# One rounded maximum per query, products of two steps in a row, reciprocals spread by head, and maxima copied out by ScalarE

## The diff under test

One maximum per query: `neg_max` is rounded to the matmul's type as it is taken, the two splits on VectorE go, `max_rows` has 8 rows rather than 16, and one row of `q_stack` holds maxima against one row of ones. `scores` contracts 96 rows and `scores_t` 97, so no zeros are stored, loaded or set back, and POOL's memset of `rec_bc` goes.

The transpose of the maxima goes into the free quarter of bank 5, that of the second transposed score tile, between the two matmuls of `scores_t`; ScalarE copies it out after the exponentials of that step. The second `scores_t` matmul of the next step waits for that copy.

TensorE's loop does both halves of `times_v` in odd steps, with `scores_t` ahead of `scores` in even steps and behind it in odd ones. Load, store and spread of the sums stand on SP for all u, at other offsets, and the spread is four DMAs, one per head.

```diff
-        LOAD_SUMS = {n + (3 if u in BY_ACT else 2): u for u, n in after.items()}
-        RECIP = {n + (6 if u in BY_ACT else 5 + 2 * (u % 2)): u for u, n in after.items()}
-        STORE_RECS = {n + (8 if u in BY_ACT else 5 + 2 * (u % 2)): u for u, n in after.items()}
-        SPREAD = {n + (10 if u in BY_ACT else 7 + 2 * (u % 2)): u for u, n in after.items()}
-        DIVIDE = {n + (14 if u in BY_ACT else 10 + 3 * (u % 2)) + 2 * q: 2 * u + q
-                  for u, n in after.items() for q in range(2)}
+        LOAD_SUMS = {n + 3 - u % 2: u for u, n in after.items()}
+        RECIP = {n + 5 - u % 2: u for u, n in after.items()}
+        STORE_RECS = {n + 6 - u % 2: u for u, n in after.items()}
+        SPREAD = {n + 8 - u % 2: u for u, n in after.items()}
+        DIVIDE = {n + 11 - u % 2 + 2 * q: 2 * u + q for u, n in after.items() for q in range(2)}
...
-                eng.wait_ge(a_zero, 48)
+                eng.wait_ge(a_one, 16)
...
-                eng.dma_start(f32(q_stack[i][STACKED:P, :]), zero_scr).then_inc(a_ones[i], 16)
-                eng.dma_start(f32(k_stack[i][STACKED:P, :]), ones_scr).then_inc(a_ones[i], 16)
+                eng.dma_start(f32(k_stack[i][STACKED:STACKED + 1, :]), ones_scr).then_inc(a_ones[i], 16)
...
-                    eng.dma_start(f32(q_stack[i][STACKED:STACKED + MAXROWS, cols]),
-                                                        zero_scr[0:MAXROWS, cols]).then_inc(a_zeros[i][half], 16)
...
+                    for h in range(4):
+                        eng.dma_start(
+                            rec_bc[HEAD_DIM * h:HEAD_DIM * (h + 1), 1024 * half:1024 * (half + 1)],
+                            rec_scr[half, 4 * c + h:4 * c + h + 1, :].to_broadcast(
+                                [HEAD_DIM, SEQ // 2])).then_inc(a_bc[half], 16)
...
             def maxima_to_rows(c, s):
-
-                eng.wait_ge(m_low, c + 1)
-                nc.tensor.transpose(psum[0:2 * PAIRS, 2 * (s % 2), 3 * P:4 * P],
-                                              f32(max_split[:, c % 2, :]), ident[:, :]).then_inc(m_tr, 1)
+                h, half = divmod(c, 2)
+                eng.wait_ge(maxed, 4 * c + 4)
+                if s <= ST_LAG:
+                    eng.wait_ge(v_out, TILES)
+                    if c:
+                        eng.wait_ge(m_row, c)
+                else:
+                    eng.wait_ge(expd, 2 * (s - ST_LAG))
+                nc.tensor.transpose(psum[0:PAIRS, BANK_ST + 1, 3 * P:4 * P],
+                                    f32(neg_max[:, h % 2, PAIRS * half:PAIRS * (half + 1)]), ident[:, :]).then_inc(m_tr, 1)
...
+                    if e and n == 0:
+                        eng.wait_ge(m_row, 2)
+                    if e and n - 1 + ST_LAG in M_TR:
+                        eng.wait_ge(m_row, M_TR[n - 1 + ST_LAG] + 1)
+                    if e and n + ST_LAG in M_TR:
+                        maxima_to_rows(M_TR[n + ST_LAG], n + ST_LAG)
...
             for s in range(STEPS + PV_LAG + 1):
-                if 0 <= s - ST_LAG < STEPS:
+                n = s - PV_LAG
+                if n % 2 and 0 <= s - ST_LAG < STEPS:
                     scores_t(s - ST_LAG)
...
-                n = s - PV_LAG
-                if n > 0:
-                    times_v(n - 1 + n % 2, 1 - n % 2)
+                if n % 2 == 0 and 0 <= s - ST_LAG < STEPS:
+                    scores_t(s - ST_LAG)
+                if n > 0 and n % 2 == 0:
+                    for part in range(2):
+                        times_v(n - 1, part)
...
+            def evacuate_rows(c):
+                eng.wait_ge(m_tr, c + 1)
+                if c >= 2:
+                    eng.wait_ge(a_rows[c % 2], 16 * (c // 2))
+                nc.scalar.copy(max_rows[:, c % 2, :], psum[0:PAIRS, BANK_ST + 1, 3 * P:4 * P]).then_inc(m_row, 1)
...
                 if 0 <= s - ST_LAG < STEPS:
                     exponentials(s - ST_LAG)
+                if s in M_TR:
+                    evacuate_rows(M_TR[s])
...
-                if n in M_TR:
-                    eng.wait_ge(m_tr, M_TR[n] + 1)
```

More of the change, by code:

```diff
@@ L143, in build @@
         NWO = 5
-        zero_set, a_zero = steps("zero_set"), steps("a_zero")
+        a_one = steps("a_one")
         const_set, mask_set, ident_cast = steps("const_set"), steps("mask_set"), steps("ident_cast")
@@ L165, in build @@
         a_ones = [steps(f"a_ones{i}") for i in range(NSTACK)]
-        a_zeros = [[steps(f"a_zeros{i}{half}") for half in range(2)] for i in range(NSTACK)]
         a_rows = [steps(f"a_rows{i}") for i in range(2)]
@@ L575, in scores @@
                     eng.wait_ge(filled, h + 1)
[L576 removed]
+                    eng.wait_ge(a_ones[h % NSTACK], 16)
                 if j in (0, half_from(h) // (2 * P)):
@@ L670, in _ @@
                         eng.wait_ge(maxed, s - 1)
-                if s in M_TR:
+                if s in M_TR and s < ST_LAG:
                     maxima_to_rows(M_TR[s], s)
@@ L1023, in _ @@
                     for half in range(2):
-                        eng.wait_ge(a_bc[half], 16 * CHUNKS)
+                        eng.wait_ge(a_bc[half], 64 * CHUNKS)
                     for i in (2, 3):
```

132 lines of the change are left out of this document (33 added, 99 removed).

## The program it belongs to

```
q = rmsnorm(q, q_norm_w); k = rmsnorm(k, k_norm_w)     # then rope on both
mask = (q_idx >= k_idx) & (q_idx - k_idx <= WINDOW - 1)
scores = jnp.einsum('bqhd,bkhd->bhqk', q, k) * scale
scores = jnp.where(mask[None, None, :, :], scores, jnp.float32(-jnp.inf))
probs = jax.nn.softmax(scores, axis=-1)
o = jnp.einsum('bhqk,bkhd->bqhd', probs, v).reshape(b, s, h)
x = x + o @ Wo
x = x + ffn(layernorm(x))          # ternary x, ternary weight plus a variation
```

## Baseline

| | |
|---|---|
| median of 3 runs | 561.16 us (555.36 to 561.59) |
| the profiled execution | 562.22 us, its span 560.3 us |
| granted TensorE clock, mean | 0.939 of full speed |
| TensorE busy (matmuls) | 477.7 us, 85% |
| VectorE busy | 382.6 us, 68% |
| ScalarE busy | 212.1 us, 38% |
| POOL busy | 226.4 us, 40% |
| chain that ended last | TensorE 47%, DMA 23%, VectorE 13%, POOL 6% |

### Its profile

How to read it: one execution, slowest core, us unless ns; L and a number is a source line. 1 busy time by engine, 2 the same in 40 slices (tenths; PEclk the granted TensorE clock), 3 DMA queues, 4 the chain that set the end, 5 groups by cost and what they waited for, 6 DMA issues and landing times.

```text
span 560.3 us, 10469 instructions
## 1 busy us (share of the span) xinstructions
PE 477.7 (85%) x3648; PEld 338.8 (60%) x3648; DVE 382.6 (68%) x808; ACT 212.1 (38%) x464; POOL 226.4 (40%) x351
## 2 busy tenths in 40 slices
PE   1897997997997518797997799988997998788997
PEld 1685886786885305454664466555664656666775
DVE  3798478578377718484885888776775710798994
ACT  2451332233133114353554355534554471322121
POOL 2175288288297013242443244333443372423000
PEclk9998999999999858798999799988999799798999
DMA  8520466553548569766566455654454104302433
GB/s 289 202 77 0 168 207 227 176 173 143 187 152 216 199 181 235 256 170 159 142 179 165 117 168 142 183 150 113 138 143 122 50 23 127 99 23 75 135 110 132
DMA packets 42776, 83.41 MB, mean 149 GB/s; under 512 B 6803, under 2 KB 13747, under 8 KB 42471
## 3 DMA queue, kind: packets, MB, share of 16 engines
q1 hardware_dynamic: 40205, 79.40, 46.5%
q10 hardware_dynamic: 2520, 3.34, 2.1%
HBM read 48.12 MB, written 30.15 MB: 140 GB/s over the span
## 4 chain that ended last, share of the span: by engine, by line
PE 47%; DMA 23%; DVE 13%; POOL 6%; issue 5%; SPq 3%; ACT 2%; DVEq 0%; ACTq 0%; POOLq 0%
PE psum L658 12%; PE psum L622 9%; DMA rec_bc<-rec_scr 8%; DMA region_w<-max_rows 6%; PE psum L525 6%; PE psum L593 5%; PE psum L731 5%; PE psum L511 4%; PE psum L703 3%; DMA rec_scr<-recs 2%; SPq L310 2%; DMA qk_scr<-region_t 2%; POOL normed L983 2%; DVE region_o L1076 2%; DMA region_m<-in_x 2%
## 5 line engine op out<-in xcount | busy, mean ns | idle before, releaser
L849 ACT ACTIVATE region_m<-psum 128x384 f32<-128x384 f32 (+2 forms) x256 | 106.5, 468 | 134.9 <-PE psum L622 122.5
L1010 POOL TENSOR_SCALAR_AFFINE_SELECT region_m<-region_m 128x256 f32<-128x256 f32 x128 | 52.1, 407 | 167.0 <-ACT region_m L849 166.7
L658 PE MATMUL psum<-region_m,v 128*32 128x128 f32 (+1 forms) x992 | 113.8, 339 | 0.0
L658 PE MATMUL psum<-region_m,ones 128*32 128x128 f32 (+1 forms) x992 | 113.7, 338 | 0.0
L593 PE MATMUL psum<-region_w 128*128 128x384 f32 (+2 forms) x256 | 70.8, 362 | 29.4 <-DMA region_w<-qk_scr 15.7
L511 PE MATMUL psum<-region_t,region_w 128*128 128x512 f32 x384 | 93.6, 401 | 1.4 <-ACT region_t L763 1.4
L1169 DVE COPY_PREDICATED psum<-mask,psum 128x256 f32<-128x256 uint32 x128 | 54.5, 425 | 54.3 <-PE psum L593 38.9
L622 PE MATMUL psum<-region_w 128*128 128x384 f32 (+2 forms) x256 | 80.5, 397 | 12.7 <-DMA region_w<-max_rows 11.5
L511 PEld LDWEIGHTS psum<-region_t,region_w 128*128 128x128 f32 x384 | 72.5, 191 | 18.1 <-ACT region_t L763 1.8
L1183 DVE TENSOR_REDUCE neg_max<-psum 128x2 f32<-128x512 f32 x112 | 76.6, 684 | 2.5
L658 PEld LDWEIGHTS psum<-region_m,v 128*32 128x32 f32 x992 | 52.0, 112 | 42.6 <-issue 25.7
(11 more groups left out here) (88 smaller groups left out, 548.0 us busy)
## 6 DMA issues: line engine op xcount, KB each, us to landing
region_w<-qk_scr SPq DMA_DIRECT2D x60, 384.0 KB, 4.9
qk_scr<-half_h SPq DMA_DIRECT2D x56, 256.0 KB
region_m<-in_x SPq DMA_DIRECT2D x32, 256.0 KB, 3.4
qk_scr<-normed SPq DMA_DIRECT2D x28, 256.0 KB
region_o<-normed SPq DMA_DIRECT2D x64, 64.0 KB
out<-normed SPq DMA_DIRECT2D x16, 256.0 KB, 2.0
rec_bc<-rec_scr ACTq DMA_DIRECT2D x6, 512.0 KB
qk_scr<-region_t SPq DMA_DIRECT2D x8, 256.0 KB
```

Of the source, the lines that this page charges most:

```text
L658: last = nc.tensor.matmul(psum[32 * r:32 * r + 32, BANK_O + c % 2, at:at + P * width], w, probs, start=start, stop=stop, tile_position=(0, ...
L849: nc.scalar.activation(prob[:, n % NPT, e, 0:cols], psum[:, BANK_ST + e, 0:cols], ACT.Exp, scale=SCALE).then_inc(expd, 1)
L1010: nc.gpsimd.affine_select(out=near, in_=near, compare_op=ALU.is_ge, fill=0.0, base=0, pattern=[[0, 2], [1, P]], channel_multiplier=-1).the ...
```

## Expected

TensorE's order was taken to bound calm heads, and transfers, chiefly the reciprocals' spread, the disturbed ones. The terms -1.0 - 4.4 - 2.3 - 5.0 + 2.9 - 17.9 - 2.5 sum to -30.2, from 562.2 to 532.0 us; range 517 to 551.

## On the chip

The changed kernel takes 540.26 us (median of four executions, 533.95 to 542.48); the kernel before, run beside it, 560.74 us. The forecast was 532.0 with a range of 517 to 551: the direction and the range held, the point lies 8 us low. The profiled execution of after is the shortest of its four, 533.95 us with a span of 532.2; against the profiled 562.2 of before that is -28.3, where the sum of the prediction was -30.2.

A forecast was written before the change was run, and what follows sets the result against it.

The forecast's parts named there:

- Spread by head: Disturbed attention heads: four transfers on SP land in some 6 us; ideal -23.9, less 6 given back, -17.9.
- Rival two: Reciprocals' spread lands no sooner because its source limits it; 17.9 and 2.5 are lost, 552.4 us; chance 0.18.
- The 6 us that come back: Attention: narrower places and SP's in-order waits cost 1 us on each of six spreads.
- rival three: Spread is quick but SP's queue chokes, delaying maxima and divisions by 2 us at each of six; about 545; chance 0.12.
- Zeros and ones: Dropped transfers of zeros and ones: -1.0 at the start, -4.4 ahead of attention, -2.3 for the third pair; together -7.7.
- term of -4.4: Between 171 and 183 us, two dropped pairs of loads no longer precede the stores the chain waits on; 0 to -4.7.
- third pair: Third dropped pair of loads, queued ahead of maxima issued at 219.43 us: -2.3.
- Pairs: TensorE's attention steps by twos: 3.26 us a pair against 3.36, -5.0 in all; last five pairs cost +2.9.
- rival one: Pairing in attention pays in full, since the second scoresT doesn't wait for ScalarE; another 12 us less, 520; chance 0.10.
- Maxima: Attention: VectorE's dropped splits lie within its slack and ScalarE's added copies are hidden; taken at 0.
- Rival four: Every second transfer of maxima comes late, 2.5 us for each of 16; 41 us, 573; chance 0.06.
- Tail: Behind attention, the last spread takes 6 us instead of 8.79, so TensorE restarts sooner: -2.5 (0 to -5.4).

The follow-up runs named there:

- e1: Changed kernel with the spread of the reciprocals as one transfer leading with 4 heads again, still issued by SP: 569.53 us, 1.013 of the kernel before.
- e4: Kernel before with only the spread changed, to four transfers of 32 rows, still issued by ScalarE at the old places: 545.22 us, 0.974 of the kernel before.
- e9: Changed kernel with the rows of maxima issued by ScalarE, behind its copies, instead of SP: 539.18 us, 0.962 of the kernel before.
- e10: Changed kernel with the last ten steps unpaired and wider places for the first six spreads: 534.15 us, 0.949 of the kernel before.
- e5b: Changed kernel with stores and loads of zeros and ones put back, the store of zeros into 30 rows: 548.47 us, 0.981 of the kernel before.
- r_after: The changed kernel run again unchanged, for a second profile: 544.54 us, 0.969 of the kernel before.
- e5: Changed kernel with stores and loads of zeros and ones put back, the store in 31 rows: 557.23 us, 0.991 of the kernel before.
- e8: Changed kernel with all exponentials cut to their first 128 columns: 526.93 us in a single run.
- e3: Changed kernel with pairs only while there are scores and the old order in the last ten steps: 540.61 us, 0.959 of the kernel before.

## Review

### Why the prediction was right, and where not

*Spread by head.* The cause was read rightly and is shown by undoing it (e1: +23 us of span) and by doing it alone (e4: -20.6 us in heads 4 to the end of products, where the term's ideal was -23.9). Rival two, a limit at the source, falls: the same bytes take 3.9 to 4.9 us in after instead of 8.8 to 14.5, and alone they keep the engines 0.84 busy at 328 GB/s instead of 0.26 at 99. The Trainium skill ("DMA: Bandwidth & Descriptors", section "Rules for kernel authors") has a leading dimension of c below 16 confine a transfer to at most c engines and advises a multiple of 16 to use all; the trace now agrees with both halves, 0.26 for 4 and 0.84 for 32.

*The 6 us that come back.* The size was about right and the place half: heads 6, 7, 10, 11 and 14 stand 8 to 9 us above the calm 13.2 to 13.5 in after, so that the term is -15, not -17.9; heads 7, 11 and 15 came down further than forecast, head 10 rose. The prediction put 1 us on each spread, from the narrower places and from SP's order together. Of the two, rows held up on SP cost some 1 to 2 us (e9) and the places the larger part, of which e10 got 4 back. What the sum named but didn't price is the store of the reciprocals: on SP it lands after 4.3 us, its place is two steps (3.3 us) ahead of the spread's, as it was before, and SP stood 6.1 us for it. That is the sign that the prediction gave for rival three, and rows and divisions do wait behind it, 3.2 and 5.1 us: half of rival three came in, at some 9 us for all spreads where it had 12 to 14 and the forecast 6.

*Zeros and ones.* The rows of the chain are as predicted: 10.82 became 6.93 and ended at 198.2. Of the term of -4.4, h0 to s6 gives 2.8 in the profile and 3.0 by e5b (19.8 against 16.8 in r_after). The rest is in the two chains: the store that is waited for starts 4.2 us after h0 in before (192.17 - 187.93) and 5.3 in after (191.27 - 185.97), so the first scores moved ahead of it by 1.1. The mean end of that store is 205.7 us in the three profiles with zeros (e5 apart) and 199.4 in the ten without: 6.3 us for the terms of -1.0 and -4.4 together, about right within the scatter of the first stretch. The third pair, -2.3, fits the mean of s6 to h4, 53.8 in the four profiles with zeros and 50.9 in the ten without; single profiles scatter by more than that. The -1.0 at the start can't be told from the scatter of the first stretch.

*Pairs.* The step that named ScalarE as the limit held, and e8 eases it. That the pair came out at 3.27 where the sum had 3.26 is luck in part: without a transpose the second scoresT stands at 1.47 and not 1.57, since the 0.10 for its weights isn't there, and from it to the next pair it is 1.80 and not 1.69. The change-of-mode rule, by which the pair would gain 0.34, is rival one; it falls, since B waits, though with short exponentials a pair has about that gain. A calm head came out at 13.17 instead of 13.0 to 13.1, since the pair with a transpose of maxima between the scoresT takes 3.36: 0.07 a pair where the sum has 0.10. The last pairs cost 2.9, as worked out, and e3 gets 3.0 back. The net of -2.1 was not seen: the unpaired kernel is no slower, by the ratios 3 to 11 us faster. Part of the reason is seen, head 10, which pairs make 2.3 us longer; why its wait is longer in pairs is open.

*Maxima.* Rival four falls: in calm heads nothing waits for a row. Taking the ScalarE copy at 0 is right for its own cost.

*Tail.* End of products to the restart of L697 was 15.8 us (463.5 to 479.37) and is 13.1 (437.2 to 450.30): -2.8 where -2.5 was worked out. The hit is luck in part: from the first issue to the last landing this spread takes 4.4 us (443.69 to 448.06) and not the 6 of the sum, but the store ahead of it starts 0.6 later after the products and takes 2.75 us instead of 1.68, which gives 1.6 back. In the second profile the restart is as early, 13.5, but the later stages are longer, and the rest as a whole is 96.9 against 96.8.

*The point.* The sum was made from profile to profile, and there it is 1.9 off, -28.3 against -30.2. That is luck: the profile of after is the shortest of its executions. The medians differ by 20.5 us, and the span of r_after lies 17.8 below that of before, so the sum was some 10 us too large. By the stretches of the table r_after gives +0.4, -2.7, -0.9, -14.7 and +0.1 us, where the sum had -1.0, -4.4, -2.3, -20.0 (spread and pairs) and -2.5. The largest miss is the -20.0: the spread is 3 us short of its term, and pairs did not bring theirs. r_after lies 10.3 us above the first profile ahead of h0, in heads 0 to 3 and behind attention, where transfers meet differently from one execution to the next. What decides them stays open.

### What to carry to other kernels

Before moving a slow broadcast elsewhere in the order, look at how many DMA engines it is given: a share of 4/16 in a window where it runs alone said more than its place in the queue, and the new layout alone brought no less in its stretch than the whole change (20.6 and 15.3 us). Don't tighten the places that follow a transfer in the same edit that makes it quick; the store ahead of it, 4.9 us in the chain here, now takes as long as the transfer. And where a matmul order is rearranged to save a change of mode, first count when the reader of the same banks is done.

### What the runs showed of the hardware that was not expected

A store from 31 rows, 248 KB, went through one DMA engine (share 0.06, 24 to 29 GB/s until about 30 us) and held back a load of x by 8 us (12.83 against 4.98); with a store from 30 rows the load is as early as in the kernel before. The Trainium skill ("DMA: Bandwidth & Descriptors", section "Why a DMA increments its semaphore by 16 and not by 1") says that the number of engines is the largest up to 16 that divides the slowest dimension of both sides, which makes 1 of 31 and 15 of 30; the trace agrees for 31.

A wait in a head cost more than itself, by the clock. In head 6 of e1 TensorE stood from 291.5 to 297.75 us, 6.2 us, and the head is 9.3 us longer than a calm one there (22.76 against 13.45). The windows (columns as in the earlier trace rows, no engine shown) have the granted clock at the lower of its two levels (1.2 and 2.4 GHz), 0.50, from 294 us on, and for over 4 us after TensorE had work again; some 6 us at half the clock make the other 3:

```profile
294.00:302.00 8.00, 0.50 0.29 79
304.00:306.00 2.00, 1.00 0.86 217
```
